# Splitting the maxima and adding the residual on GpSimd, with the turn of the maxima one unit later

**Profiler page.** How to read it: one execution, slowest core, us unless ns; L and a number is a source line. 1 busy time by engine, 2 the same in 40 slices (tenths; PEclk the granted TensorE clock), 3 DMA queues, 4 the chain that set the end, 5 groups by cost and what they waited for, 6 DMA issues and landing times.

```text
span 318.1 us, 8289 instructions
## 1 busy us (share of the span) xinstructions
PE 278.4 (88%) x2996; PEld 163.3 (51%) x3002; DVE 252.9 (80%) x822; ACT 217.7 (68%) x407; POOL 83.6 (26%) x132
## 2 busy tenths in 40 slices
PE   0999877685869899899999999889899999999994
PEld 0655544353545556556666656544455555555552
DVE  7367767777879999999899986737989889885566
ACT  1588865344537687787778878638768769678674
POOL 7557864331292000994000001101101101100000
PEclk9999997879689999999999999999999999999997
DMA  6659999999404454000000000000010100101102
GB/s 168 108 162 284 267 261 300 302 340 356 140 4 101 104 142 105 4 4 8 6 6 4 4 4 5 3 0 0 2 33 1 35 10 23 33 1 34 35 0 66
DMA packets 25275, 27.57 MB, mean 87 GB/s; under 512 B 2566, under 2 KB 23430, under 8 KB 23686
## 3 DMA queue, kind: packets, MB, share of 16 engines
q1 hardware_dynamic: 24438, 26.95, 30.4%
q0 software_dynamic: 512, 0.13, 0.3%
q10 hardware_dynamic: 288, 0.00, 0.0%
HBM read 18.16 MB, written 8.39 MB: 83 GB/s over the span
## 4 chain that ended last, share of the span: by engine, by line
PE 52%; DVE 28%; issue 6%; DMA 5%; ACT 5%; SPq 4%; POOL 0%; DVEq 0%; another core or an unknown queue 0%
PE bank L1261 22%; DVE negmax L681 12%; PE bank L1043 6%; PE bank L1150 6%; PE bank L1007 5%; DMA op_most<-op_most 3%; SPq L259 3%; PE bank L1271 2%; DVE ctxn L759 2%; DMA scr<-qkp 2%; PE bank L1281 2%; PE bank L1181 2%; DVE work L643 1%; DVE xn L628 1%; DVE zmax L832 1%
## 5 line engine op out<-in xcount | busy, mean ns | idle before, releaser
L681 DVE TENSOR_REDUCE negmax<-bank 128x4 f32<-128x512 f32 x128 | 83.2, 683 | 15.4 <-PE bank L1043 14.6
L469 ACT ACTIVATE probs<-bank 128x512 f32<-128x512 f32 x128 | 74.1, 596 | 28.2 <-PE bank L1137 26.5
L1261 PE MATMUL bank<-w1t,xqT 128*128 128x512 f32 x192 | 88.4, 599 | 1.3 <-ACT bank L517 1.3
L1261 PEld LDWEIGHTS bank<-w1t,xqT 128*128 128x128 f32 x192 | 34.2, 190 | 33.8 <-issue 32.0
L357 POOL TENSOR_TENSOR rstd<-vare,minus_half 128x4 f32<-128x4 f32 x16 | 16.8, 1048 | 127.6 <-DVE vare L624 127.3
L1150 PE MATMUL bank<-probs,v_all 128*18 128x128 f32 x1024 | 44.5, 282 | 2.3 <-ACT probs L469 1.3
L1043 PE MATMUL bank<-op_most 64*128 64x128 bf16 x448 | 41.7, 226 | 5.2 <-DVE negmax L681 3.5
L1137 PE MATMUL bank<-op_most 64*128 64x128 bf16 x448 | 43.1, 224 | 0.0
L1043 PEld LDWEIGHTS bank<-op_most 64*128 64x128 bf16 x448 | 25.1, 97 | 24.2 <-DVE negmax L681 13.3
L339 POOL MEMSET op_most<- 128x512 f32 x56 | 26.5, 524 | 11.6 <-DVE xn L628 11.5
L556 ACT ACTIVATE z<-z,zsc 128x512 f32<-128x512 f32 x28 | 18.6, 710 | 15.9 <-DVE zsc L842 15.9
(11 more groups left out here) (136 smaller groups left out, 451.6 us busy)
## 6 DMA issues: line engine op xcount, KB each, us to landing
op_most<-scr SPq DMA_DIRECT2D x42, 256.0 KB, 8.6
scr<-qkp SPq DMA_DIRECT2D x6, 768.0 KB, 6.0
ctx_sb<-in_ctx_dram SPq DMA_DIRECT2D x8, 256.0 KB, 6.0
out_dram<-osb SPq DMA_DIRECT2D x7, 256.0 KB, 2.3
x_all<-in_x_dram SPq DMA_DIRECT2D x3, 512.0 KB, 8.0
scr<-op_most SPq DMA_DIRECT2D x2, 768.0 KB, 10.9
op_last<-scr SPq DMA_DIRECT2D x6, 256.0 KB, 4.6
x_all<-in_x_dram SPq DMA_DIRECT2D x2, 256.0 KB, 3.1
```

What stands on the lines that cost most here:

```text
L469: act.activation(probs[N % PRING][:, :], tbank[n % TRING][:, :], ACT.Exp, scale=SCALE).then_inc(S["exp_ok"], 1)
L681: dve.tensor_reduce(negmax[N // 8 % 2][:, b % 2, h0:h0 + 7:2], sbank[N % SRING][:, :].rearrange("p (h k) -> p h k", h=4), AX.X, ALU.max, n ...
L1261: last = pe.matmul(ybank[b][:, :], xqT[u][:, b, tap:tap + T], w1t[:, tap, :], start=False, stop=(tap == TAPS - 1), skip_group_check=True)
```

**Timings so far.**

- median of 3 runs: 317.95 us (317.13 to 322.63)
- the profiled execution's own time: 319.88 us
- its span, mean granted clock: 318.1 us, 0.962
- TensorE busy: 278.4 us, 88%
- VectorE busy: 252.9 us, 80%
- ScalarE busy: 217.7 us, 68%
- GpSimd busy: 83.6 us, 26%
- maxima of a unit (line 681, VectorE), mean of one: 683 ns
- exponentials of a unit (line 469, ScalarE), mean of one: 596 ns
- copy of the turned context, 128x256 (line 479, ScalarE), mean of one: 381 ns
- chain that ended last, by engine: TensorE 52%, VectorE 28%, issue 6%, DMA 5%, ScalarE 5%

**Reference program.**

```python
q, k, v = heads(layernorm(x) @ Wq + bq), heads(ctx @ Wk + bk), heads(ctx @ Wv + bv)
idx = top_k(norm(q), T // 2)
scores = q[idx] @ k[idx].T / sqrt(8)
full[idx] = softmax(scores) @ v[idx]
x = x + (full @ Wo + bo)
h = bit_linear(layernorm(x), w1)
h = silu(depthwise_conv1d(h, conv_w, conv_b))
x = x + bit_linear(h, w2)
```

**Change tried.** The split of the maxima of pairs 2 to 15 goes from VectorE to GpSimd. For pairs 0 to 13, ScalarE copies the projection from the bank to `ctxT`, and GpSimd adds this copy to x; pairs 14 and 15 keep VectorE's addition from the bank. GpSimd's work on the weights is cut into pieces that stand between these steps. The turn of the maxima on TensorE goes from after unit 1 to after unit 2 of a pair, ScalarE's copy of it from after unit 2 to after unit 3. The waits that followed `x1_ok` on TensorE follow `proj_sb`. VectorE waits on `nm_lo` before it overwrites maxima.

```diff
@@ -373,12 +373,24 @@
             pool.wait_ge(S["xn_ok"], NG)
             mask_rows(NSETS - 2)
             pool.wait_ge(S["bo_in"], 32)
-            for g in range(NG):
-                xbo(g)
             projections_over(pool)
-            pool.wait_ge(S["t_done"], UNITS)
-            pool.wait_ge(S["w_step"], 5)
-            pool.wait_ge(S["cw_in"], 32)
+            def split(p):
+
+                pool.wait_ge(S["max_ok"], 8 * (p + 1))
+                pool.wait_ge(S["nm_ps"], p - 1)
+                pool.wait_ge(S["nm_lo"], p)
+                whole = negmax[p % 2][:, :, :].rearrange("p b (f k) -> p b f k", f=2)
+                pool.tensor_copy(nmb[p % 2][:, :, :, 0, :], whole).then_inc(S["nm_hi"], 1)
+                pool.wait_ge(S["nm_hi"], p + 1)
+                pool.tensor_tensor(nmb[p % 2][:, :, :, 1, :], whole, nmb[p % 2][:, :, :, 0, :], ALU.subtract)\
+                    .then_inc(S["nm_lo"], 1)
+
+            def residual(p):
+                pool.wait_ge(S["proj_sb"], p + 1)
+                pool.wait_ge(S["xbo_ok"], p // 2 + 1)
+                xb = x_all[:, p * 2 * D:(p + 1) * 2 * D]
+                pool.tensor_tensor(xb, ctxT[:, :], xb, ALU.add).then_inc(S["x1_ok"], 1)
+
             tstep = [0]
 
             def chain(ins):
@@ -387,17 +399,51 @@
                 pool.wait_ge(S["t_step"], tstep[0])
 
             w1f = w1_n[:, :, :].rearrange("p c d -> p (c d)")
-            for wf, k in ((w1f, 0), (w2_n[:, :], 1)):
+
+            def ternary(wf, k):
                 chain(pool.tensor_scalar(wtmp[:, :], wf, wsc[:, k:k + 1], ROUND, ALU.mult, ALU.add))
                 chain(pool.tensor_scalar(wtmp[:, :], wtmp[:, :], ROUND, 1.0, ALU.subtract, ALU.min))
                 chain(pool.tensor_scalar(wf, wtmp[:, :], -1.0, None, ALU.max))
 
-            chain(pool.tensor_scalar(w1f, w1f, winv[:, 0:1], None, ALU.mult))
-            for c in range(CT):
+            def taps(c):
                 for k in range(TAPS):
                     pool.tensor_scalar(wtap[:, c, k, :], w1_n[:, c, :], cw[:, c, k:k + 1], None, ALU.mult)\
                         .then_inc(S["wtap_ok"], 1)
+
+
+            for g in range(NG // 2):
+                xbo(g)
+            split(2)
+            for g in range(NG // 2, NG):
+                xbo(g)
+            for p in range(3, 7):
+                split(p)
+                residual(p - 3)
+            pool.wait_ge(S["t_done"], UNITS)
+            pool.wait_ge(S["w_step"], 5)
+            pool.wait_ge(S["cw_in"], 32)
+            ternary(w1f, 0)
+            split(7)
+            residual(4)
+            ternary(w2_n[:, :], 1)
+            split(8)
+            residual(5)
+            chain(pool.tensor_scalar(w1f, w1f, winv[:, 0:1], None, ALU.mult))
+            taps(0)
+            split(9)
+            residual(6)
             mask_rows(NSETS - 1)
+            taps(1)
+            split(10)
+            residual(7)
+            taps(2)
+            split(11)
+            residual(8)
+            taps(3)
+            for p in range(12, NP):
+                split(p)
+                residual(p - 3)
+            residual(NP - 3)
 
             for g in range(3):
                 inv_std(S["var3"], S["rstd3"], g + 1)
@@ -476,7 +522,14 @@
             def turned(p):
                 act.wait_ge(S["cT2_ps"], p + 1)
                 act.wait_ge(S["proj_ps"], p)
+                if p < NP - 1:
+                    act.wait_ge(S["x1_ok"], p)
                 act.activation(ctxT[:, :], mbank[:, 0:2 * T], ACT.Copy).then_inc(S["cT2_sb"], 1)
+
+            def projected(p):
+
+                act.wait_ge(S["proj_ps"], p + 1)
+                act.activation(ctxT[:, :], mbank[:, 0:2 * D], ACT.Copy).then_inc(S["proj_sb"], 1)
 
             def weights(i):
                 act.wait_ge(S["wtr_ps"], i + 1)
@@ -490,10 +543,12 @@
                         exponentials(t, n)
                         if n % 4 == 0 and beta >= 1:
                             context(beta - 1)
+                        if n % 8 == 1 and beta >= 4:
+                            projected(beta // 2 - 2)
                         if n % 8 == 5 and beta >= 3:
                             turned(beta // 2 - 1)
                     p = 2 * s + n // 8 - 1
-                    if n % 8 == 2 and 2 <= p < NP:
+                    if n % 8 == 3 and 2 <= p < NP:
                         maxima(p)
                     if t == NG - 1 and n in (0, 1, 4, 5):
                         weights((0, 1, 4, 5).index(n))
@@ -761,7 +816,9 @@
                                   ALU.mult).then_inc(S["ctxn_ok"], 1)
 
             def residual(p):
+
                 dve.wait_ge(S["proj_ps"], p + 1)
+                dve.wait_ge(S["x1_ok"], p)
                 dve.wait_ge(S["xbo_ok"], p // 2 + 1)
                 xb = x_all[:, p * 2 * D:(p + 1) * 2 * D]
                 dve.tensor_tensor(xb, mbank[:, 0:2 * D], xb, ALU.add).then_inc(S["x1_ok"], 1)
@@ -775,13 +832,11 @@
                         weigh(p - 1)
                     if n % 8 == 3 and bt >= 2:
                         weigh_rden(p - 1)
-                    ps = 2 * s + n // 8 - 1
-                    if n % 8 == 0 and 2 <= ps < NP:
-                        split(ps)
                     if s < NG:
+                        if n % 8 == 0 and 2 * s + n // 8 >= 2:
+
+                            dve.wait_ge(S["nm_lo"], 2 * s + n // 8 - 1)
                         maximum(s, n)
-                    if n % 8 == 0 and bt >= 4:
-                        residual(p - 2)
                     if n % 8 == 3 and bt >= 2:
                         weigh_mask(p - 1)
                     if n in beside:
@@ -1116,7 +1171,7 @@
             turn_max(1)
 
             def weight_sums():
-                pe.wait_ge(S["x1_ok"], 4)
+                pe.wait_ge(S["proj_sb"], 4)
                 pe.wait_ge(S["w_step"], 2)
                 pe.matmul(psW, ones[:, :], wabs[:, :], start=True, stop=True).then_inc(S["wabs_ps"], 1)
 
@@ -1160,7 +1215,9 @@
 
             def turn_ctx(p):
                 pe.wait_ge(S["ctxn_ok"], p + 1)
-                if p > 0:
+                if 0 < p < NP - 1:
+                    pe.wait_ge(S["proj_sb"], p)
+                elif p > 0:
                     pe.wait_ge(S["x1_ok"], p)
                 if p in (0, 7):
 
@@ -1186,7 +1243,7 @@
                 if m0 == 0:
                     pe.wait_ge(S["v_sb"], NG)
                 else:
-                    pe.wait_ge(S["x1_ok"], 7)
+                    pe.wait_ge(S["proj_sb"], 7)
                 for m in range(m0, m1):
                     pe.transpose(mbank[:, (m - m0) * 128:(m - m0 + 1) * 128], maskT[:, m, :], ident[:, :]).then_inc(S["m_ps"], 1)
 
@@ -1226,7 +1283,7 @@
                             pv_of(N - 2)
                             pv_of(N - 1)
                     p = 2 * s + n // 8 - 1
-                    if n % 8 == 1 and 2 <= p < NP:
+                    if n % 8 == 2 and 2 <= p < NP:
                         turn_max(p)
                     if t == 0 and n == 1:
                         query_masks(0, NSETS - 1)
```

More of the change, by code:

```diff
@@ L166, in xattn_ffn_kernel @@
             n_ps sq_ok top_step maskT_ok negm_ok m_ps mask_ok v_sb xbo_ok
-            s_done max_ok t_done exp_ok pv_unit cU_ok nat_ps att_step ctxn_ok cT2_ps cT2_sb proj_ps x1_ok
+            s_done max_ok t_done exp_ok pv_unit cU_ok nat_ps att_step ctxn_ok cT2_ps cT2_sb proj_ps proj_sb x1_ok
             nm_hi nm_lo nm_ps nm_ok
```

**Outcome.** The kernel now needs 1.8% more time.

| | before | changed |
|---|---|---|
| median of 4 runs | 318.89 us (317.13 to 322.63) | 326.37 us (323.69 to 329.09) |
| ratio, with 95% interval | | 1.0181 [1.0107, 1.0256] |
| VectorE busy in the profiled execution | 252.9 us | 243.7 us |
| GpSimd busy | 83.6 us | 100.2 us |
| ScalarE busy | 217.7 us | 218.1 us |

The changed kernel is slower by 1.8%, some 5.8 us; by the interval it is between 1.1% and 2.6%. Two of the four changed runs, the profiled one (328.75 us) among them, ran in a slower state of the chip; they are in the median but not in the ratio, and the changed kernel is traced again in the fourth experiment.

A forecast was written before the change was run, and what follows sets the result against it. It took TensorE to bound the settled attention pairs, and VectorE the earlier pairs with selection. Its terms: 317.95 - 1.6 (selection pairs) - 1.4 (last group's wait) + 0.5 (ScalarE) = 315.5 us, between 312.0 and 318.8.

The forecast's parts named there:

- The settled pairs, bounded by TensorE, gain about nothing: Settled attention pairs, 7.1 us each: VectorE already waits 0.35 us for TensorE at the fourth unit, so about no gain.
- The pairs with selection fall from 7.3 to 7.1 us, 1.6 us in all: Some eight earlier pairs, where VectorE also selects top queries and TensorE waits for it: at best 0.2 us each, 1.6 us.
- About 11 us of work leaves VectorE: Two split operations and the residual addition leave VectorE: 0.8 us per pair for 14 pairs, some 11 us.
- The extra copy on ScalarE loses 0.5 us: Attention stage: extra copy and later turn push ScalarE's exponentials by up to 0.4 us; 0.5 us lost over the stage.
- an exponential late in every pair: Sixth unit's exponential 0.2 to 0.3 us late behind two copies, TensorE waits 14 times: 319.5 us; no separate chance given.
- The wait of 1.9 us in front of the residual moves to GpSimd, 1.4 us gained: Last group: VectorE's 1.9 us wait for a projection, with feed-forward quantisation queued behind, goes to GpSimd; 1.4 us gained.

The follow-up runs named there:

- the fourth experiment: The changed kernel run again with no edit, for a trace on the same chip as the other follow-ups: 326.40 us, ratio 1.0172 to the kernel before.

**Why the prediction was wrong.**

It forecast 315.5 us, in 312.0 to 318.8; the changed kernel took 326.37 us in the median, ratio 1.0181 [1.0107, 1.0256] to the kernel before.

**The main cause.** GpSimd's list is worked off in order. The change put the residual of pair 13, which waits for a projection in the middle of the last group, ahead of the small power operation `rstd` (the reciprocal deviation, 1.04 us on GpSimd) that the first feed-forward group needs. `rstd` started at 200.8 us where its input was ready at 191.4 us. VectorE waited 8.5 us for it, and the weighting of the context of pair 14, queued behind it on VectorE, held TensorE for 6.3 us. This was shown both ways. With `rstd` alone moved ahead of that residual the kernel took 317.48 us against 320.40 us for the kernel before on the same chip (ratio 0.9935 [0.9897, 0.9973]). With nothing of the change but a late `rstd`, the kernel before took 327.51 us (ratio 1.0208 [1.0135, 1.0280]).

- **The settled pairs, bounded by TensorE, gain about nothing: nearly right.** TensorE is busy for 6.74 of 7.00 us in them before and after. A pair went from 7.11 to 7.01 us, both in the changed kernel and with the split and the turn alone. Whether the split's leaving VectorE or the later turn gave the 0.1 us was not separated.
- **The pairs with selection fall from 7.3 to 7.1 us, 1.6 us in all: right in size.** From the split of pair 3 to that of pair 9, the kernel before takes 45.75 us and the changed one 44.20 us, 1.55 us less: 0.26 us each in six pairs, where 0.2 us each in eight was forecast. With 0.5 us from the settled pairs that makes 2.0 us. These are single traces; in another trace of the changed kernel pair 3 ran in part at the lower clock, and only pairs 4 to 9 show the gain, 1.1 us. Here too the split and the later turn were not separated.
- **About 11 us of work leaves VectorE: it was 9.2 us.** The 11 us add up the durations in the rows, which overlap. From start to start the two split operations and the addition fill 0.67 us per pair, not 0.8, which is 9.4 us in 14 pairs. This miss in size changes none of the terms of the sum.
- **The extra copy on ScalarE loses 0.5 us: open.** Pairs 3 to 14 take 79.2 us with the moved residual and its copy, in two traces, and 78.9 us without, in one. That is 0.3 us the way that was forecast, and the intervals of the run times do not tell the two kernels apart. The strongest way to a slower kernel that was named, an exponential late in every pair, did not happen: the kernel has the same 7.01 us per settled pair with and without the copy. Its 319.5 us do not come out of its own terms either: 14 times 0.2 to 0.3 us is 2.8 to 4.2 us, which on 317.95 us is over 320 unless one of the two forecast gains is kept.
- **The wait of 1.9 us in front of the residual moves to GpSimd, 1.4 us gained: this step failed.** The wait did move, but the prediction asked only what had been queued behind it on VectorE, not what is now queued behind it on GpSimd. The diff showed the answer: the three calls for `rstd` stand directly below the residual of pair 13. In place of a gain of 1.4 us, the last group (from the last maxima to the first product of the convolution) grew by 8.4 us, from 20.3 to 28.7 us. And the 1.4 us were not to be had: with `rstd` put ahead of the residual the last group still took 20.5 us, since VectorE then waited 1.99 us for TensorE's turn of the next context.

How the 8.4 us come about, in the second trace of the changed kernel: from the last maxima to the weighting of pair 14's context it is 14.0 us before and 20.0 us after, 6.0 us more: VectorE waits 8.5 us for `rstd` there, where it had waited 1.9 us for the projection. From there to the first product of the convolution it is 6.3 us before and 8.7 us after, another 2.4 us. In that second part TensorE's granted clock was at its lower level, 1.2 GHz, from the idle stretch until about 212 us, and sixteen products took 1.06 us where they had taken 0.63. Over the 54 products that both traces have from the turn of pair 14's context on to the turns for the first feed-forward group, the durations add up to 6.7 us against 4.5, so the clock can make up most of the 2.4 us; no run tested it apart. The net is 8.4 - 2.0 = 6.4 us by these single traces, and 5.5 to 5.8 us by the ratios of the run times.

The Trainium skill, page "PSUM — Partial Sum Buffer", section "Engine vs sequencer instructions", says that the queues of ScalarE, VectorE and GpSimd are strictly first in, first out. The traces agree: the power operation with its input ready for 9.4 us did not pass the waiting residual. Of the clock, the Trainium skill, page "TensorE: Matmul & The Clock Gate", section "Part 1: The HAM clock gate", says that an idle array falls back from 2.4 to 1.2 GHz; the second trace of the changed kernel agrees, with a granted clock of 0.51 in the 4 us from 202 to 206 us, in which TensorE did nothing, and 1.00 in the same stretch of the kernel before.

**What to carry to other kernels.**

When a step that waits moves to an idle engine, read what stands behind it in that engine's list as well as what it leaves behind: an engine with 26% of busy time can still hold the one small instruction that two other engines are waiting for. Put short work whose input is ready early ahead of steps that wait late, above all where one stage of the kernel runs into the next. Here one line's position was worth 8 us, and the 9 us of work taken off VectorE, together with the later turn, were worth 2.

**What the runs showed of the hardware.**

Here an idle stretch of TensorE cost more than its length. After 6.3 us of standing still, the clock was granted at 0.50 from 206 to 210 us, and the stretch up to the convolution was 2.4 us longer than before. GpSimd was slower at the moved steps than VectorE: the addition over 128x256 took 0.73 us against 0.41 (GpSimd read ScalarE's copy, VectorE the bank), a split operation 0.21 to 0.25 us against 0.19. In the settled pairs, with GpSimd busy for 2.6 of 7.0 us, VectorE's maxima took no longer than before (680 ns against 681 in the median). One short operation of VectorE did: with `rstd` ahead of the residual, the mask product beside GpSimd's addition in the last group took 0.50 us, and 0.19 us one pair earlier.
